# Stack loads of an attention stage: product-term slices moved by 13 transfers a round in place of 24, terms in another order

## The chip, the cores and the metric

The kernel runs on one core of one Trainium2 chip. The metric is the device time of one execution in microseconds (us). The kernel before the change took 1518.87 us, the median of 3 runs (1518.86 to 1522.41). A profile was taken of one execution; all rows below come from it.

## The reference, cut to what matters

The reference is a small language model tower over 8 sequences of 512 tokens with 128 features, in float32: an embedding and 8 layers of convolutions with layer norms, then one attention layer, then a mixture of experts. The change lies in the attention layer, which computes two softmax maps and subtracts one from the other:

```
q1 = heads(x @ Q1_w.T);  k1 = heads(x @ K1_w.T + K1_b)
q2 = heads(x @ Q2_w.T);  k2 = heads(x @ K2_w.T + K2_b)
a1 = softmax(einsum('bhqd,bhkd->bhqk', q1, k1) / 4)
a2 = softmax(einsum('bhqd,bhkd->bhqk', q2, k2) / 4)
o  = einsum('bhqk,bhkd->bhqd', a1 - lam * a2, v)        # 8 heads of 16 features
```

## The kernel before, in words

The program has three stages, one after the other: `tower` (embedding and convolutions), `attention` and `experts`. The attention stage handles the 8 sequences one after another as a pipeline of rounds. A round t has four groups g of 16 units u (`GROUPS`, `UNITS`); each engine's program is written out by hand, unit by unit, in its `step(t, g, par)`, and semaphores hold the engines together.

**How a score is computed.** TensorE multiplies bf16 operands here. Each of q1, k1, q2, k2 (index j = 0 to 3; even j is a query, odd j a key) is split into three bf16 planes, high, middle and low, whose sum is the float32 value. A product q times k is then the sum of six products of planes, the *terms* (high-high, high-middle, middle-high, middle-middle, high-low, low-high). Instead of six matmuls over the 16 features of a head, the planes are stacked along the partitions: `stack[par][j]` is a tile of 128 partitions (rows) x 8 heads x 512 tokens in bf16, 8 KB in each row. Rows `term_row(m, k)` to `+16` hold the plane that term k needs. One matmul over 96 rows (plus 2 rows with the negated row maxima and padding) then sums all terms (L786, `ps_e`). A first matmul over only the three largest terms, 48 rows, gives the maxima of the rows (L771, `ps_m`), which VectorE reduces (L1224). `par` is the round's parity: there are two sets of four stacks.

**How the stacks are filled.** The work for sequence t + 1 is done during round t. TensorE projects (L714), ScalarE writes q32 (the float32 value) and the high plane (L916, L917), VectorE or GpSimd takes the rest (L1174, L1035), ScalarE writes the middle plane (L922), GpSimd the low one (L1039); all three planes lie in `parts[:, j % 2, plane, :]`. The DMAs are all issued by SyncE (SP), in this order:

- `keep_parts(b, j)` (L632) waits until the planes are complete (L629) and writes them to the DRAM scratch `dram["parts"][j]`, 384 KB, plane by plane.
- `load_stack(b, j, par)` (L635 to L641) waits until that write has landed, then issues `TERMS` = 6 loads of 128 KB, one for each term: 16 rows of the stack (one for each feature d of a head) from the plane `(Q_PART, K_PART)[j % 2][k]`. In DRAM the 16 x 8 x 512 values of a plane are one contiguous block, 8 KB for each row of the stack.
- In every group the maxima of the group before go the same way: `mp` to DRAM (L671, 8 KB), a wait, and back into two rows of stacks 0 and 2 (L674, two transfers of 4 KB).

In round t, SP's order around the loads is the one below. SP runs it strictly in sequence: the last load waits for the write of plane set 3, and the maxima of group 2 (in `step` of group 3) come behind the last load.

```python
if g == 1:
    keep_parts(t + 1, 0); keep_parts(t + 1, 1)
if g == 2:                       # after the maxima of group 1
    keep_parts(t + 1, 2)
    load_stack(t + 1, 0, 1 - par); load_stack(t + 1, 1, 1 - par); load_stack(t + 1, 2, 1 - par)
    keep_parts(t + 1, 3)
    load_stack(t + 1, 3, 1 - par)
```

TensorE waits for all four stacks of sequence t at the top of round t (g = 0, u = 0), before its first `ps_m` matmul (in round 0 for stacks 0 and 1, and at u = 8 for 2 and 3). The first score matmul of the round waits for the maxima of the group before last. The stacks of sequence 0 are loaded before round 0, in `first()`.

Of the kernel before, what the change touches and what calls it, by code (L numbers as in the profile page):

```python
# [10 lines left out]
ALU = mybir.AluOpType  # L11
ACT = mybir.ActivationFunctionType
# [3 lines left out]
B, S, D = 8, 512, 128  # L16
# [406 lines left out]
HEADS, HD = 8, 16  # L423
# [1 line left out]
GROUPS = 4  # L425
UNITS = 16
TERMS = 6
Q_PART = (0, 0, 1, 1, 0, 2)
K_PART = (0, 1, 0, 1, 2, 0)
KT = TERMS * HD  # L430
KM = KT + 2
NR = 11
# [2 lines left out]
MAX_TERMS = 3  # L435
MAXIMA_AT = (KT, 0)
K_ROWS = (KM, 64 + MAX_TERMS * HD)

def term_row(m, k):  # L440

    return k * HD if m == 0 else (64 + k * HD if k < MAX_TERMS else (k - MAX_TERMS + 1) * HD)

def attention_constants(nc, ctx):
# [29 lines left out]
def attention(nc, io, X, H2, Z2, picks, picked, dram, consts, consts_in, passed, over):  # L475
# [7 lines left out]
    with ExitStack() as ctx:  # L483
# [23 lines left out]
        q32 = sb("q32", [P, S])  # L507
        rest = sb("rest", [P, S])
        parts = sb("parts", [P, 2, 3, S], BF16)
        stack = [[sb(f"stack{p}{j}", [P, HEADS, S], BF16) for j in range(4)] for p in range(2)]  # L510
# [49 lines left out]
        psB, psC = bank("psB"), bank("psC")  # L560
# [28 lines left out]
        loaded = [sem(f"loaded{j}") for j in range(4)]  # L589

        sp_passed, pool_passed, act_passed, dve_passed = passed
# [34 lines left out]
        @block.sync  # L626
        def _(sp):
            def keep_parts(b, j):
                sp.wait_ge(parts_ready, 4 * b + j + 1).then_inc(sp_passed, 1)  # L629
                if not (isinstance(b, int) and b == 0):  # L630
                    sp.wait_ge(loaded[j], 16 * TERMS * b).then_inc(sp_passed, 1)
                sp.dma_start(dram["parts"][j].rearrange("a p t -> p a t"), parts[:, j % 2]).then_inc(stored[j], 16)  # L632

            def load_stack(b, j, par):
                sp.wait_ge(stored[j], 16 * b + 16).then_inc(sp_passed, 1)  # L635
                if not (isinstance(b, int) and b < 2):

                    sp.wait_ge(smm_done, 4 * UNITS * (b - 1)).then_inc(sp_passed, 1)
                for k in range(TERMS):
                    part = (Q_PART, K_PART)[j % 2][k]  # L640
                    sp.dma_start(stack[par][j][term_row(j // 2, k):term_row(j // 2, k) + HD],  # L641
                                 dram["parts"][j, part].rearrange("(d h) t -> d h t", h=HEADS)
                                 ).then_inc(loaded[j], 16)

            def first():
                keep_parts(0, 0)
                keep_parts(0, 1)
                load_stack(0, 0, 0)
                keep_parts(0, 2)  # L650
                load_stack(0, 1, 0)
                keep_parts(0, 3)
                sp.wait_ge(stack_cleared, 4).then_inc(sp_passed, 1)
                load_stack(0, 2, 0)
                load_stack(0, 3, 0)
                sp.wait_ge(consts_ready, 2).then_inc(sp_passed, 1)
                for p in range(2):
                    for j in (1, 3):
                        sp.dma_start(stack[p][j][MAXIMA_AT[j // 2]:MAXIMA_AT[j // 2] + 2].rearrange("a h (n c) -> a (h n) c", c=P),
                                     ones[0:KM - KT, :].unsqueeze(1).to_broadcast([KM - KT, HEADS * QT, P])  # L660
                                     ).then_inc(ones_rows, 16)

            def step(t, g, par):
                if has(t, g, "Mprev"):

                    n, b, gg, flip = at(t, g, 1)
                    p = par ^ flip
                    sp.wait_ge(rows_ready, n + 1).then_inc(sp_passed, 1)
                    if not (isinstance(n, int) and n == 0):
                        sp.wait_ge(rows_loaded, 32 * n).then_inc(sp_passed, 1)  # L670
                    sp.dma_start(dram["rows"].rearrange("a u t -> u a t"), mp[:]).then_inc(rows_stored, 16)  # L671
                    sp.wait_ge(rows_stored, 16 * n + 16).then_inc(sp_passed, 1)
                    for m in range(MAPS):
                        sp.dma_start(stack[p][2 * m][MAXIMA_AT[m]:MAXIMA_AT[m] + 2, 2 * gg:2 * gg + 2, :],  # L674
                                     dram["rows"][:, 8 * m:8 * m + 8, :].rearrange("a (h q) t -> a h (q t)", h=2)
                                     ).then_inc(rows_loaded, 16)
                if has(t, g, "F"):
                    if g == 1:
                        keep_parts(t + 1, 0)
                        keep_parts(t + 1, 1)  # L680
                    if g == 2:
                        keep_parts(t + 1, 2)
                        load_stack(t + 1, 0, 1 - par)
                        load_stack(t + 1, 1, 1 - par)
                        load_stack(t + 1, 2, 1 - par)
                        keep_parts(t + 1, 3)
                        load_stack(t + 1, 3, 1 - par)

            run(sp, step, first)

        @block.tensor
        def _(pe):
# [39 lines left out]
            def step(t, g, par):  # L732
# [17 lines left out]
                for u in range(UNITS):  # L750
                    if has(t, g, "M"):
                        if (t, g) == (0, 0):
                            if u % 8 == 0:
                                for j in (0, 1) if u == 0 else (2, 3):
                                    pe.wait_ge(loaded[j], 16 * TERMS * (t + 1))
                            slots = (u,)
                        else:
                            if g == 0 and u == 0:
                                for j in range(4):
                                    pe.wait_ge(loaded[j], 16 * TERMS * (t + 1))  # L760
                            slots = (u, u + 1) if u % 2 == 0 else ()
                        if slots:
                            m = 4 * UNITS * t + UNITS * g + slots[-1]
                            if m >= 3:
                                pe.wait_ge(max_ready, m - 2)
                        for s in slots:
                            m = 4 * UNITS * t + UNITS * g + s
                            mp_, i = scores_at(t, g, s)
                            h, q = 2 * g + i // 4, i % 4
                            r = 64 * mp_  # L770
                            pe.matmul(ps_m[m % 3][:], stack[par][2 * mp_][r:r + MAX_TERMS * HD, h, q * P:(q + 1) * P],  # L771
                                      stack[par][2 * mp_ + 1][r:r + MAX_TERMS * HD, h, :], start=True, stop=True
                                      ).then_inc(mxmm_done, 1)
# [110 lines left out]
        def _(act):  # L884
# [21 lines left out]
            def split(b, j):  # L906

                n = 4 * b + j
                act.wait_ge(proj_done, n + 1)
                if not (isinstance(n, int) and n == 0):  # L910
                    act.wait_ge(rest_ready, n)
                if not (isinstance(n, int) and n < 2):
                    act.wait_ge(stored[j ^ 2], (16 * b if j < 2 else 16 * b + 16))
                bias = {"bias": kbias[:, j:j + 1]} if j % 2 else {}
                f = ACT.Identity if j % 2 else ACT.Copy
                act.activation(q32[:], psC[:], f, **bias)  # L916
                act.activation(parts[:, j % 2, 0, :], psC[:], f, **bias).then_inc(hi_ready, 1)  # L917

            def middle(b, j):
                n = 4 * b + j  # L920
                act.wait_ge(rest_ready, n + 1)
                act.activation(parts[:, j % 2, 1, :], rest[:], ACT.Copy).then_inc(mid_ready, 1)  # L922

            def values(b, par):
                act.wait_ge(v_done, b + 1)
# [75 lines left out]
        def _(pool):  # L1001
# [29 lines left out]
            def take_rest(b, j):  # L1031

                pool.wait_ge(hi_ready, 4 * b + j + 1).then_inc(pool_passed, 1)
                pool.wait_ge(parts_ready, 4 * b + j).then_inc(pool_passed, 1)
                pool.tensor_tensor(rest[:], q32[:], parts[:, j % 2, 0, :], ALU.subtract).then_inc(rest_ready, 1)  # L1035

            def low(b, j):
                pool.wait_ge(mid_ready, 4 * b + j + 1).then_inc(pool_passed, 1)
                pool.tensor_tensor(parts[:, j % 2, 2, :], rest[:], parts[:, j % 2, 1, :], ALU.subtract  # L1039
                                   ).then_inc(parts_ready, 1)  # L1040

            def first():
# [96 lines left out]
        def _(dve):  # L1139
# [29 lines left out]
            def take_rest(b, j):  # L1169
                n = 4 * b + j  # L1170
                dve.wait_ge(hi_ready, n + 1)
                if not (isinstance(n, int) and n == 0):
                    dve.wait_ge(parts_ready, n)
                dve.tensor_tensor(rest[:], q32[:], parts[:, j % 2, 0, :], ALU.subtract).then_inc(rest_ready, 1)  # L1174

            def first():
                for part in range(3):
# [731 lines left out]
```

## Time and profile before

| | |
|---|---|
| median of 3 runs | 1518.87 us (1518.86 to 1522.41) |
| the profiled execution | 1516.85 us |
| its span, first to last instruction | 1514.8 us |
| mean granted TensorE clock | 0.933 of full speed |
| TensorE, matmul | busy 1326.2 us (88%) |
| VectorE | 1005.4 us (66%) |
| ScalarE | 702.4 us (46%) |
| GpSimd | 534.7 us (35%) |
| loads of the stacks | 192 transfers of 128 KB |

The share of busy time is a mean over three stages; the attention stage lies from about 440 to 1100 us of the span. An engine's idle time is charged to what released it. SPq is the queue of SyncE, the engine that issues nearly all DMAs; the time of a row of SPq is from the start of its first issue to the end of its last one, not that of the transfers.
### The profile page before, as it was taken

Reading aid. Unit: us, or ns where it says so; the run is one execution under the profiler, and the core shown is the slowest. Engines: PE = TensorE matmul, PEld = TensorE weight load, DVE = VectorE, ACT = ScalarE, POOL = GpSimd, SP = SyncE. Lnnn points to the kernel's source line nnn. Section 1 sums busy time; section 2 is a strip of 40 time slices with the busy share of each in tenths; the row PEclk is TensorE's granted clock in tenths of the full one; section 3 lists DMA queues with packets and bytes.
Section 4 is the critical chain, followed back from the end, with each engine's and each line's share of the span. In section 5 each row is a group of like instructions: output and inputs, shape, how many; then the busy total and the mean of one; then the engine's idle time right before and its main releaser. Section 6 shows DMA issues by size and latency. Waiting matters only on the chain. (4 is left out here: it accounts for less than half of the span.)

```text
span 1514.8 us, 26460 instructions
## 1 busy us (share of the span) xinstructions
PE 1326.2 (88%) x8628; PEld 800.1 (53%) x8628; DVE 1005.4 (66%) x2235; ACT 702.4 (46%) x1330; POOL 534.7 (35%) x607
## 2 busy tenths in 40 slices
PE   6999999999965879787787979798489999999995
PEld 5999999999951223222222323222246665544442
DVE  6566666666563658777786868685347775577775
ACT  3433343334422558676675757576244444322221
POOL 2221122111212212366666666646100000277774
PEclk9999999999975789998999989899689999999998
DMA  7950000000006425171707070700078888567798
GB/s 219 405 217 1 0 0 0 0 0 0 1 1 127 84 44 106 33 136 34 147 32 129 28 125 28 120 8 10 0 260 288 285 282 282 188 186 185 188 183 95
DMA packets 99820, 168.80 MB, mean 111 GB/s; under 512 B 20143, under 2 KB 61494, under 8 KB 96534
## 3 DMA queue, kind: packets, MB, share of 16 engines
q1 hardware_dynamic: 90518, 152.18, 35.7%
q0 software_dynamic: 9216, 15.58, 6.8%
q8 instruction: 41, 0.67, 0.2%
q14 instruction: 45, 0.37, 0.1%
HBM read 95.97 MB, written 74.97 MB: 113 GB/s over the span
## 5 line engine op out<-in xcount | busy, mean ns | idle before, releaser
L1224 DVE TENSOR_REDUCE nm<-ps_m 128x1 f32<-128x512 f32 x512 | 336.2, 680 | 118.9 <-PE ps_m L771 116.7
L954 ACT ACTIVATE ex<-ps_e 128x512 f32<-128x512 f32 x512 | 295.7, 599 | 170.8 <-PE ps_e L786 163.7
L1823 POOL DMA_INDIRECT got<-expert_out,idx x144 | 141.4, 982 | 260.2 <-DMA expert_out<-yt 216.7
L786 PE MATMUL ps_e<-stack 98*128 98x512 bf16 (+1 forms) x512 | 200.3, 402 | 21.1 <-ACT ex L954 11.2
L209 PE MATMUL y<-conv_w,X 128*128 (+1 forms) x1536 | 183.3, 277 | 0.0
L771 PE MATMUL ps_m<-stack 48*128 48x512 bf16 x512 | 110.7, 415 | 81.8 <-DMA stack<-parts_scratch 64.7
L209 PE MATMUL y<-conv_w,hidden 128*128 (+1 forms) x1536 | 182.0, 275 | 0.0
L209 PEld LDWEIGHTS y<-conv_w,X 128*128 128x128 f32 x1536 | 178.0, 193 | 0.0
L209 PEld LDWEIGHTS y<-conv_w,hidden 128*128 128x128 f32 x1536 | 176.6, 192 | 0.0
L161 POOL TENSOR_TENSOR X<-X,gb 128x512 f32<-128x512 f32 x64 | 66.5, 1039 | 305.9 <-PE y L209 305.9
L1081 POOL DMA_INDIRECT dispatched<-R,sidx x144 | 142.7, 991 | 63.8 <-issue 48.8
L368 DVE TENSOR_REDUCE sumsq<-sq 128x4 f32<-128x512 f32 x128 | 87.7, 685 | 98.1 <-ACT sq L268 98.1
L786 PEld LDWEIGHTS ps_e<-stack 98*128 98x128 bf16 (+1 forms) x512 | 48.2, 98 | 197.2 <-ACT ex L954 124.6
L746 PE MATMUL ps_o<-ex,Vx 128*32 128x512 f32 x1024 | 143.3, 632 | 2.7 <-ACT ex L954 0.7
L268 ACT ACTIVATE sq<-y 128x512 f32<-128x512 f32 x128 | 76.5, 598 | 143.3 <-PE y L209 143.3
L771 PEld LDWEIGHTS ps_m<-stack 48*128 48x128 bf16 x512 | 25.7, 94 | 174.9 <-issue 97.4
L1682 ACT ACTIVATE act_g<-pg 128x512 f32<-128x512 f32 x66 | 39.4, 597 | 132.5 <-PE pg L1600 129.6
L380 DVE TENSOR_TENSOR z_tower<-y,rstd 128x512 f32<-128x512 f32 x128 | 88.5, 691 | 7.4 <-DVE rstd L374 0.3
L169 PE MATMUL t<-ident_t,z_tower 128*128 128x128 f32 x544 | 81.5, 273 | 4.1 <-DVE z_tower L362 2.3
L273 ACT ACTIVATE std<-sumsq,eps_tower 128x4 f32<-128x4 f32 x128 | 38.1, 297 | 99.0 <-DVE sumsq L368 99.0
L1702 DVE TENSOR_TENSOR hid<-pu,act_g 128x384 f32<-128x384 f32 x64 | 35.6, 556 | 70.1 <-ACT act_g L1656 70.0
L1650 ACT ACTIVATE xT<-px 128x384 f32<-128x384 f32 x128 | 56.1, 488 | 55.9 <-PE px L1560 55.7
(214 smaller groups left out, 1976.1 us busy)
## 6 DMA issues: line engine op xcount, KB each, us to landing
dispatched<-zrow SPq DMA_DIRECT2D x48, 512.0 KB, 5.5
stack<-parts_scratch SPq DMA_DIRECT2D x192, 128.0 KB, 4.7
rows<-dispatched SPq DMA_DIRECT2D x32, 768.0 KB, 5.2
expert_out<-yt SPq DMA_DIRECT2D x32, 768.0 KB, 3.8
gates_spread<-dense_gates SPq DMA_DIRECT2D x128, 128.0 KB, 3.6
parts_scratch<-parts SPq DMA_DIRECT2D x32, 384.0 KB, 2.7
wgu<-in_experts_gu SPq DMA_DIRECT2D x64, 128.0 KB, 2.0
wdn<-in_experts_down SPq DMA_DIRECT2D x64, 64.0 KB, 1.8
```

The source lines that it names most:

```text
L169: last = pe_.transpose(dst[:, q * P:(q + 1) * P], src[:, q, :], ident[:])
L209: last = pe_.matmul(ps_y[c % RING][:, q, :], src[:, s, q * P + t:q * P + t + P], W[:, layer, n, t, :], start=(t == 0), stop=(t == TAPS - 1))
L268: act.activation(sq[:, c % 2, :], ps_y[c % RING][:].rearrange("p q d -> p (q d)"), ACT.Square).then_inc(sq_ready, 1)
L368: dve.tensor_reduce(sumsq[:, c % RING, :], sq[:, c % 2, :].rearrange("p (q d) -> p q d", q=QT), AX.X, ALU.add).then_inc(sumsq_ready, 1)
L380: dve.tensor_tensor(z[:, c % RING], ps_y[c % RING][:], rstd[:, c % RING, :].unsqueeze(2).to_broadcast([P, QT, D]), ALU.mult).then_inc(z_re ...
L746: last = pe.matmul(ps_o[32 * j:32 * j + 32, :], Vx[p][:, c, 2 * gg + j % 2, :], ex[:, 4 * (c % 2) + j, :], start=(c == 0), stop=(c == QT - 1))
L771: pe.matmul(ps_m[m % 3][:], stack[par][2 * mp_][r:r + MAX_TERMS * HD, h, q * P:(q + 1) * P], stack[par][2 * mp_ + 1][r:r + MAX_TERMS * HD, ...
L786: pe.matmul(ps_e[u % 2][:], stack[p][2 * m_ + 1][0:K_ROWS[m_], h, c * P:(c + 1) * P], stack[p][2 * m_][0:K_ROWS[m_], h, :], start=True, st ...
L954: act.activation(ex[:, 4 * (c % 2) + u % 4, :], ps_e[u % 2][:], ACT.Exp, scale=float(HD) ** -0.5).then_inc(exp_done, 1)
L1081: pool.indirect_dma_start(dram["rows_x"], bass.IndirectOffsetOnAxis(ap=sidx[:, q, k:k + 1], axis=0), R[par][:, q, :], None, bounds_check=E ...
L1224: dve.tensor_reduce(nm[:, g % 2, col:col + 1], ps_m[m % 3][:], AX.X, ALU.max, negate=True).then_inc(max_ready, 1)
L1823: pool.indirect_dma_start(got[m % NG][:, k, :], None, dram["rows_y"], bass.IndirectOffsetOnAxis(ap=idx[:, m, k:k + 1], axis=0)).then_inc(g ...
```

## The change

The six loads of a stack become two to four loads (13 in place of 24 for the four stacks). `STACK_LOADS[j]` names for each load the first row and the planes of its neighbouring terms. To make planes neighbours, the key planes stand in another order in `parts` (`PLACE`: high at 1, middle at 2, low at 0), and the six terms stand in another order in the stack; the set of terms and the first three, which the maxima use, are as before. Where two neighbouring terms need the same plane, or planes 0, 1, 0, 1, the source is repeated by an outermost dimension of size 2 with step 0; for planes 0 and 2 it is sliced by an outermost dimension of size 2; planes 0 and 1 are sliced in the same way and adjoin in DRAM. The destination has 64, 32 or 16 rows. Bytes, waits and issue order are otherwise those of before. The counts of the semaphores `loaded[j]` follow.

```diff
-Q_PART = (0, 0, 1, 1, 0, 2)
-K_PART = (0, 1, 0, 1, 2, 0)
+PLACE = ((0, 1, 2), (1, 2, 0))
+STACK_LOADS = (((0, (0, 1, 0, 1)), (64, (0, 2))),
+               ((0, (1, 1)), (32, (2, 2)), (64, (0, 1))),
+               ((16, (1,)), (32, (0, 2)), (64, (0, 1)), (96, (0,))),
+               ((16, (2,)), (32, (0, 1)), (64, (1, 1)), (96, (2,))))
...
-                    sp.wait_ge(loaded[j], 16 * TERMS * b).then_inc(sp_passed, 1)
+                    sp.wait_ge(loaded[j], 16 * len(STACK_LOADS[j]) * b).then_inc(sp_passed, 1)
...
-                for k in range(TERMS):
-                    part = (Q_PART, K_PART)[j % 2][k]
-                    sp.dma_start(stack[par][j][term_row(j // 2, k):term_row(j // 2, k) + HD],
-                                 dram["parts"][j, part].rearrange("(d h) t -> d h t", h=HEADS)
+                image = dram["parts"][j].rearrange("a (d h) t -> (a d) (h t)", h=HEADS)
+                for row, spans in STACK_LOADS[j]:
+                    src = image[spans[0] * HD:(spans[0] + 1) * HD]
+                    if len(spans) == 2 and spans[0] == spans[1]:
+                        src = src.unsqueeze(0).to_broadcast([2, HD, HEADS * S])
+                    elif len(spans) == 2:
+                        src = dram["parts"][j].rearrange("a (d h) t -> a d (h t)", h=HEADS)[
+                            spans[0]:spans[1] + 1:spans[1] - spans[0]]
+                    elif len(spans) == 4:
+                        src = image[0:2 * HD].unsqueeze(0).to_broadcast([2, 2 * HD, HEADS * S])
+                    sp.dma_start(stack[par][j][row:row + len(spans) * HD].rearrange("p h t -> p (h t)"), src
                                  ).then_inc(loaded[j], 16)
...
-                act.activation(parts[:, j % 2, 0, :], psC[:], f, **bias).then_inc(hi_ready, 1)
+                act.activation(parts[:, j % 2, PLACE[j % 2][0], :], psC[:], f, **bias).then_inc(hi_ready, 1)
...
```

In the same way the middle and low planes (L922, L1039) and the two subtractions that read the high and middle planes (L1035, L1039, L1174) use `PLACE`, and TensorE's waits count `len(STACK_LOADS[j])` in place of `TERMS`.

## Rows read from the trace of the kernel before

**Rows 1.** The page: busy time, and the span in 40 slices.

```profile
PE 1326.2 (88%) x8628; PEld 800.1 (53%) x8628; DVE 1005.4 (66%) x2235; ACT 702.4 (46%) x1330; POOL 534.7 (35%) x607
...
DMA  7950000000006425171707070700078888567798
```

**Rows 2.** Waits: engine, line, releaser: us in total, times, longest.

```profile
PE ps_m L771 <- DMA stack<-parts_scratch: 64.7, 9, 8.6
...
SPq L635 <- DMA parts_scratch<-parts: 89.6, 9, 13.4
```

**Rows 3.** Timeline of PE: start us, us, instructions, [idle before <-releaser].

```profile
477.25 1.98 PE L771 MATMUL ps_m<-stack 48*128 48x512 bf16 x4 [8.21 <-DMA stack<-parts_scratch]
...
486.37 4.36 PE L771 MATMUL ps_m<-stack 48*128 48x512 bf16 x8 [4.17 <-DMA stack<-parts_scratch]
...
544.86 0.61 PE L771 MATMUL ps_m<-stack 48*128 48x512 bf16 x2 [8.55 <-DMA stack<-parts_scratch]
546.50 1.03 PE L786 MATMUL ps_e<-stack 98*128 98x512 bf16 x2 [1.03 <-DMA stack<-maxima_scratch]
...
613.73 0.61 PE L771 MATMUL ps_m<-stack 48*128 48x512 bf16 x2 [5.77 <-DMA stack<-parts_scratch]
...
979.00 0.61 PE L771 MATMUL ps_m<-stack 48*128 48x512 bf16 x2 [7.48 <-DMA stack<-parts_scratch]
```

**Rows 4.** Timeline of SP, before round 0 and in it: start us, us, issues.

```profile
462.94 3.18 SPq L641 DMA_DIRECT2D stack<-parts_scratch  x6
...
466.74 3.12 SPq L641 DMA_DIRECT2D stack<-parts_scratch  x6
...
472.40 8.27 SPq L641 DMA_DIRECT2D stack<-parts_scratch  x12
...
515.27 8.39 SPq L641 DMA_DIRECT2D stack<-parts_scratch  x18
523.85 0.38 SPq L632 DMA_DIRECT2D parts_scratch<-parts  x1
536.85 2.62 SPq L641 DMA_DIRECT2D stack<-parts_scratch  x6
539.66 0.32 SPq L671 DMA_DIRECT2D maxima_scratch<-mp  x1
544.86 0.53 SPq L674 DMA_DIRECT2D stack<-maxima_scratch  x2
```

**Rows 5.** Timeline of SP, the loads in round 1 and in round 6.

```profile
585.25 10.03 SPq L641 DMA_DIRECT2D stack<-parts_scratch  x18
...
948.98 8.39 SPq L641 DMA_DIRECT2D stack<-parts_scratch  x18
957.55 0.39 SPq L632 DMA_DIRECT2D parts_scratch<-parts  x1
971.01 2.62 SPq L641 DMA_DIRECT2D stack<-parts_scratch  x6
```

**Rows 6.** DMA view, 537 to 545 us: 6 stack loads and one maxima write.

```profile
GB/s 0 0 0 41 369 246 287 369 41 41 246 328 0 82 0 246 328 0 82 0 246 328 0 82 0 246 328 0 4 1 14 21 1 0 0 0 0 0 0 0
DMA packets 240, 0.80 MB, mean 99 GB/s; under 512 B 144, under 2 KB 144, under 8 KB 144
```

**Rows 7.** DMA view, 554.9 to 556.5 us: two maxima loads, outermost dimension 2.

```profile
DMA packets 8, 0.01 MB, mean 5 GB/s; under 512 B 4, under 2 KB 4, under 8 KB 8
...
stack<-maxima_scratch SPq DMA_DIRECT2D x2, 4.0 KB
```

**Rows 8.** A window in the tower, 128-row transfers: us, busy by engine, PEclk, DMA share, GB/s.

```profile
75.00:76.00 1.00, 1.00 (x11) 1.00 (x10) 0.60 (x3) 0.30 (x1) 0.00 (x0) 1.00 1.03 410
```

**Rows 9.** Windows around the first stall between rounds.

```profile
512.30:536.30 24.00, 23.41 (x124) 6.39 (x122) 18.42 (x34) 17.71 (x32) 3.34 (x3) 0.96 0.85 133
...
540.00:544.80 4.80, 0.00 (x0) 0.00 (x0) 0.00 (x0) 0.00 (x0) 0.00 (x0) 0.63 0.65 80
544.80:551.00 6.20, 5.11 (x17) 0.97 (x18) 2.58 (x4) 2.10 (x4) 0.00 (x0) 0.50 0.00 1
```

More of the change, by code:

```diff
@@ L437 @@
 K_ROWS = (KM, 64 + MAX_TERMS * HD)
-def term_row(m, k):
-    return k * HD if m == 0 else (64 + k * HD if k < MAX_TERMS else (k - MAX_TERMS + 1) * HD)
 def attention_constants(nc, ctx):
@@ L754, in step @@
                                 for j in (0, 1) if u == 0 else (2, 3):
-                                    pe.wait_ge(loaded[j], 16 * TERMS * (t + 1))
+                                    pe.wait_ge(loaded[j], 16 * len(STACK_LOADS[j]) * (t + 1))
                             slots = (u,)
@@ L759, in step @@
                                 for j in range(4):
-                                    pe.wait_ge(loaded[j], 16 * TERMS * (t + 1))
+                                    pe.wait_ge(loaded[j], 16 * len(STACK_LOADS[j]) * (t + 1))
                             slots = (u, u + 1) if u % 2 == 0 else ()
@@ L921, in middle @@
                 act.wait_ge(rest_ready, n + 1)
-                act.activation(parts[:, j % 2, 1, :], rest[:], ACT.Copy).then_inc(mid_ready, 1)
+                act.activation(parts[:, j % 2, PLACE[j % 2][1], :], rest[:], ACT.Copy).then_inc(mid_ready, 1)
             def values(b, par):
@@ L1034, in take_rest @@
                 pool.wait_ge(parts_ready, 4 * b + j).then_inc(pool_passed, 1)
-                pool.tensor_tensor(rest[:], q32[:], parts[:, j % 2, 0, :], ALU.subtract).then_inc(rest_ready, 1)
+                pool.tensor_tensor(rest[:], q32[:], parts[:, j % 2, PLACE[j % 2][0], :], ALU.subtract).then_inc(rest_ready, 1)
             def low(b, j):
                 pool.wait_ge(mid_ready, 4 * b + j + 1).then_inc(pool_passed, 1)
-                pool.tensor_tensor(parts[:, j % 2, 2, :], rest[:], parts[:, j % 2, 1, :], ALU.subtract
+                pool.tensor_tensor(parts[:, j % 2, PLACE[j % 2][2], :], rest[:], parts[:, j % 2, PLACE[j % 2][1], :], ALU.subtract
                                    ).then_inc(parts_ready, 1)
@@ L1173, in take_rest @@
                     dve.wait_ge(parts_ready, n)
-                dve.tensor_tensor(rest[:], q32[:], parts[:, j % 2, 0, :], ALU.subtract).then_inc(rest_ready, 1)
+                dve.tensor_tensor(rest[:], q32[:], parts[:, j % 2, PLACE[j % 2][0], :], ALU.subtract).then_inc(rest_ready, 1)
             def first():
```

## The prediction, made before the changed kernel was run

> **What bounds the kernel now.** I read the page first. TensorE is the busiest engine, 88% of the span, and the DMA row alternates between 7 and 0 in the attention slices [rows 1]: transfers come there in bursts, one in each round. Then the waits: TensorE lost 64.7 us in 9 waits for the stack loads, and SP 89.6 us in 9 waits for the write of the planes [rows 2]. The timelines place them. Two TensorE waits, 8.21 and 4.17 us, stand at the start of round 0; the other seven, 64.7 - 12.4 = 52.3 us together or 7.5 us each, stand at the top of rounds 1 to 7 (the first, second and last are shown) [rows 3]. In each, VectorE and ScalarE are idle too [rows 9]. So the end of the last stack load sets when a round starts, and each microsecond by which it moves, up or down, is a microsecond of the kernel until the stall is used up.
>
> What sets that end: SP issues 18 loads in 8.4 us, then the write of plane set 3 at 523.85, but the write has landed only at 536.85, when SP can issue the last 6 loads; TensorE resumes at 544.86 [rows 3, 4]. From the first issue to the resumption it is 29.6 us, and 30.0 us in the last of the seven [rows 3, 5]; I use 29.8. Of these, 21.6 lie ahead of the last six loads and 8.0 behind their issue. Issuing is not the limit, moving is. The six loads alone show the beat: 246, 328, 0, 82, 0 GB/s over slices of 0.2 us, that is 131 KB, one load, each 1.0 us [rows 6]. So 18 loads take 18.0 us and 3.6 us are latency and the plane write; six take 6.0 and 2.0 are latency. 131 GB/s with the engines mostly occupied (share 0.85 [rows 9]) is a third of the 410 GB/s that 128-row transfers reach [rows 8].
>
> **The change part by part.** *Fewer issues.* 11 issues go, of about 0.47 us each (18 took 8.39 us) [rows 4]. They ran ahead of the data; worth nothing by itself in a round, since the write of set 3 would only queue earlier behind the same backlog. *Planes in another order*: the same instructions on the same shapes, nothing. *Terms in another order*: matmuls of the same rows, nothing.
>
> *Shape of the transfers.* This decides. How many of the 16 engines does a transfer use? The six loads, outermost dimension 16, made 240 packets with the maxima write: 96 of 8 KB, which is 16 for each load, and 144 small ones, of which the loads' 96 semaphore increments are 16 for each load again; the remaining 48 are the maxima write, 32 of data and 16 increments [rows 6]. The two maxima loads, outermost dimension 2 on both sides, made 8 packets: for each, 2 of 2 KB and 2 increments [rows 7]. A transfer ends with as many increments as its outermost dimension had entries, up to 16. I read it as the number of engines that share it. In the change every load of two or four terms has a source whose outermost dimension is 2; only its destination counts 32 or 64 rows. No transfer of the trace has 2 on one side and 32 on the other, so this is the step most open to error; I take 2, the smaller. The Trainium skill, DMA: Bandwidth & Descriptors, section on why a DMA increments its semaphore by 16, says the same in general: the engine count is the largest up to 16 that divides the slowest dimension of both sides, on the lowest-numbered engines, and its rules for kernel authors warn of just such a leading broadcast. Rows 6 and 7 agree where both sides are equal.
>
> One engine at full speed moves 410 / 16 = 25.6 GB/s [rows 8], so an 8 KB packet takes 0.32 us. On two engines a load of 32 rows puts 16 packets on each, 5.1 us, and one of 64 rows 32 packets, 10.2 us, and all such loads queue on the same two engines if these are always the same. Count the packets on the busier engine. Stack 0: 32 + 16 = 48. Stack 1: 16 + 16 for the repeated planes; its last load (planes 0, 1) adjoins in DRAM, so it may be merged to 32 rows and spread on 16 engines, 2 packets each, or stay at 2 engines, 16 packets. I take 2, since the 8 KB packets show that the adjoining (h, t) dimensions were merged before [rows 6]. So 34. Stack 2: 1 + 16 + 2 + 1 = 20, stack 3 the same.
>
> Per round: 102 packets x 0.32 = 32.6 us instead of 18.0, plus the 3.6; then 20 x 0.32 = 6.4 instead of 6.0, plus 2.0. Together 44.6 us for 29.8: **+14.8 us in each of 7 rounds, 104 us.** The stall becomes some 22 us. What follows a stall keeps its place: the maxima of group 2 are issued behind the last load now as then (539.66, back at 546.50 [rows 3, 4]), about 1 us of wait as before. Behind the stall the granted clock is 0.50, the lower of its two levels, for 6.2 us, after an idle stretch [rows 9]; it is so already, and I add nothing.
>
> Start of round 0: stacks 0 and 1 were issued from 462.94, and TensorE began at 477.25, then waited for stacks 2 and 3 until 486.37 [rows 3, 4]. Now 82 packets, 26.2 us, and the plane write among them end near 492, and 40 more, 12.8 us, and another plane write near 506: **+20 us.** The plane writes use all engines, thus also the two loaded ones.
>
> Sum 124 us. Three costs that the trace does not show: (a) the 64-row load with both engines at one place of the destination memory. 16 rows at once ran at 131 GB/s however many engines tried, so two engines may be held to 0.5 us for a packet instead of 0.32: 0 to +5.8 us in each of 8 sequences, 0 to 46. (b) GpSimd's scatter in five rounds shares the two engines: 0 to 15. (c) the three loads of planes 0, 1 at two engines: 42 packets x 0.32 = 13.4 us for each of 8, 0 or 107. For (a) and (b) nothing near tells, and I take a quarter to a half, 16; for (c) 0. Together +140 against the profiled execution's 1516.85, which is 2 us under the median of the runs: **1659 us**. For (a) the Trainium skill, SBUF — State Buffer, section on the DMA port swizzle, puts rows p and p + 32 on one port, which would be the full 46.
>
> **The rivals.**
> 1. *Two engines also for the adjoining planes* (c). For: they are sliced by a leading dimension of 2. Against: the merge above. 1659 + 107 = 1766.
> 2. *Faster: the destination's rows decide, all 16 engines work.* A load of 32 or 64 rows then reaches more of the memory at once. The price: 128 rows ran three times as fast as 16 [rows 6, 8], so let 32 rows take the 1.0 us of 16. Then 3 + 3 + 4 = 10 us instead of 18 ahead of the last stack and 4 instead of 6 for it: 19.8 us instead of 29.8. It decides once the loads lie under 22.3 us, where TensorE is ready: the 52.3 us go, with some 2.5 us of half-speed work per round (5.11 us busy at a clock of 0.50 [rows 9]), 17 us, and 5 at the start: 1518.9 - 74 = 1445. The same sign comes out if each two-engine load takes another pair of engines. Against it: rows 6 and 7, if increments count engines. The Trainium skill's rule in the same page, to coalesce many small transfers, would speak for this case.
> 3. *No change*: all engines work, but the rate stays 131 GB/s; bytes are the same, so 29.8 us stay. 1519.
>
> **How the numbers follow.** Forecast (two engines, adjoining planes merged) 0.52; rival 1 0.26; rival 2 0.16; rival 3 0.04; a smaller loss, 1530 to 1600, since longer stalls let GpSimd and SP catch up or two loads overlap, 0.02. The forecast's own range is 1516.85 + 104 + 14 = 1635 to 1659 + 45 = 1704. The range of all holds the forecast and rival 1: 1605 to 1800. Faster by over 0.3% 0.16, within it 0.04, slower 0.80; 0.3% is about what a measurement of this kernel can tell from none.
>
> **What the profile after would show.** The increments: a DMA view of the loads of stack 0 would count 96 packets of 8 KB and 4 small ones, not 32. The GB/s in the burst about 51, the DMA share near 2/16 instead of 0.85. SP's last load issue 36 us behind the first (21.6 now), TensorE's seven waits near 22 us each, 150 to 160 us in all, and 505 us for the second start of round 0. The work between stalls unchanged: from a resumption to the next first load 40.4 us in round 1 [rows 3, 5]. I am wrong if the share stays high during the loads (rival 2 or 3), or if the engines' packets take much more or less than 0.32 us.

## The result and the profile after

The changed kernel took 1722.03 us (median of 4 runs, 1719.39 to 1726.47), the kernel before 1519.81 us beside it (4 runs): 1.133 of the time before, 95% interval 1.1302 to 1.1359, 202 us more. The forecast was 1659 us, range 1605 to 1800: the right side and the right place, 63 us short.

The page after, to read beside [rows 1]:

```profile
span 1724.4 us, 26372 instructions
...
PE 1329.1 (77%) x8628; PEld 800.3 (46%) x8628; DVE 1005.9 (58%) x2235; ACT 702.0 (41%) x1330; POOL 534.0 (31%) x607
...
DMA  8920000000121202021311202121004888856788
...
DMA packets 97739, 168.78 MB, mean 98 GB/s; under 512 B 18063, under 2 KB 59414, under 8 KB 94454
```

Every engine does the work of before (TensorE 1329.1 us, then 1326.2); 209.6 us of span are idle time. The DMA row no longer has the 7s of the bursts, although the bytes are the same. The bursts have become long and thin. The waits of TensorE and of SP say where the time went [rows 2]:

```profile
PE ps_m L777 <- DMA stack<-parts_scratch: 272.3, 9, 33.9
...
SPq L634 <- DMA parts_scratch<-parts: 183.1, 9, 24.5
```

The timeline of TensorE, beside [rows 3]: the two waits of round 0 and the first of the seven between rounds.

```profile
501.31 1.97 PE L777 MATMUL ps_m<-stack 48*128 48x512 bf16 x4 [33.26 <-DMA stack<-parts_scratch]
...
517.95 4.36 PE L777 MATMUL ps_m<-stack 48*128 48x512 bf16 x8 [11.68 <-DMA stack<-parts_scratch]
...
602.13 0.61 PE L777 MATMUL ps_m<-stack 48*128 48x512 bf16 x2 [33.86 <-DMA stack<-parts_scratch]
```

The seven are 272.3 - 33.26 - 11.68 = 227.4 us, 32.5 each where they were 7.5: 175 us more. The second start of round 0 moved from 486.37 to 517.95: 31.6 us. Together 206.7 of the 209.6. The timeline of SP, beside [rows 4], gives the length of one such load phase:

```profile
546.86 20.16 SPq L648 DMA_DIRECT2D stack<-parts_scratch  x9
567.20 0.75 SPq L631 DMA_DIRECT2D parts_scratch<-parts  x1
592.12 1.88 SPq L648 DMA_DIRECT2D stack<-parts_scratch  x4
...
602.14 0.52 SPq L680 DMA_DIRECT2D stack<-maxima_scratch  x2
```

From the first load to the last stack's it is 45.3 us (21.6 before), from there to TensorE's resumption 10.0 us (8.0 before): 55.3 us in place of 29.6. From that resumption to the first load of the next round it is 40.3 us, as forecast (40.4). Windows of the same phase (us, busy by engine, granted clock, DMA share, GB/s):

```profile
578.00:592.00 14.00, 0.00 (x0) 0.00 (x0) 0.00 (x0) 0.00 (x0) 0.00 (x0) 0.50 0.12 49
...
602.10:608.00 5.90, 4.78 (x16) 0.79 (x17) 2.58 (x4) 2.10 (x4) 0.00 (x0) 0.50 0.01 1
```

The first of these lines settles the main step. For 14 us nothing computes, everything waits for the DMA, and the DMA share is 0.12, two sixteenths, at 49 GB/s: two engines at full speed and fourteen with nothing to do. Clock and work behind the stall are as before (5.9 us at a granted 0.50, the lower level).

The increments say which loads these are. The packets under 512 B fell from 20143 on the page before to 18063, by 2080 or 260 for each of 8 sequences. Before, 24 loads made 24 x 16 = 384 increments. If four single loads and the three of the adjoining planes 0, 1 keep 16 and the six others have 2, it is 112 + 12 = 124, and 384 - 124 = 260. With 2 for the adjoining ones as well it would be 302.

### The profile page after: what moved, and what is told of

It reads as the page before. It is cut to its first block and busy times, and to the rows that moved or that the text cites. A ratio compares the mean times of both kernels' runs of the same rounds, so it can differ in the third digit from the quotient of the medians.

```text
span 1724.4 us, 26372 instructions
## 1 busy us (share of the span) xinstructions
PE 1329.1 (77%) x8628; PEld 800.3 (46%) x8628; DVE 1005.9 (58%) x2235; ACT 702.0 (41%) x1330; POOL 534.0 (31%) x607
## 2 busy tenths in 40 slices
DMA packets 97739, 168.78 MB, mean 98 GB/s; under 512 B 18063, under 2 KB 59414, under 8 KB 94454
## 5 line engine op out<-in xcount | busy, mean ns | idle before, releaser
L777 PE MATMUL ps_m<-stack 48*128 48x512 bf16 x512 | 111.7, 419 | 288.9 <-DMA stack<-parts_scratch 272.3
```

## The experiments

Each run is a variant of the changed kernel unless it says otherwise; each was timed beside the kernel before, and its ratio is to that timing. The range behind a ratio is its 95% interval.

**Order alone.** The new order of planes and terms, one load for each term (24).

```diff
-STACK_LOADS = (((0, (0, 1, 0, 1)), (64, (0, 2))),
-               ((0, (1, 1)), (32, (2, 2)), (64, (0, 1))),
...
+STACK_LOADS = (((0, (0,)), (16, (1,)), (32, (0,)), (48, (1,)), (64, (0,)), (80, (2,))),
+               ((0, (1,)), (16, (1,)), (32, (2,)), (48, (2,)), (64, (0,)), (80, (1,))),
...
```

> The new order of planes and terms with 24 loads of 16 rows. Theory (a load whose source has an outermost dimension of 2 runs on two DMA engines, and nothing else of the change costs time): as before, 1519 us within 5. Rival (the order itself makes late planes or slow reads): near 1722.

1520.16 us, 0.9986 of before (0.9972 to 1.0001). The order costs nothing that can be measured here; its rival is out.

**Adjoining planes together, nothing repeated** (19 loads).

```diff
+STACK_LOADS = (((0, (0, 1)), (32, (0, 1)), (64, (0,)), (80, (2,))),
+               ((0, (1,)), (16, (1,)), (32, (2,)), (48, (2,)), (64, (0, 1))),
+               ((16, (1,)), (32, (0,)), (48, (2,)), (64, (0, 1)), (96, (0,))),
+               ((16, (2,)), (32, (0, 1)), (64, (1,)), (80, (1,)), (96, (2,))))
```

> 19 loads: only the adjoining planes 0, 1 are loaded together, five loads of 32 rows; the others one term each. Theory: all run on 16 engines, 16 increments for each load; between 1445 (32 rows in the time of 16, the stall gone) and 1519 (the rate stays 131 GB/s). Rival (loads of 32 rows and 8 KB per row are slow as such, whatever their source): slower than 1519, by about 5/9 of the 202 us.

1493.21 us, 0.9818 (0.9796 to 0.9839). Loads of 32 rows are not slow; they are faster for their bytes. The page has 19503 packets under 512 B, 640 fewer than before: 5 loads fewer x 16 increments x 8 sequences, so the adjoining planes run on 16 engines.

**The 64-row load in two.** The change, but stack 0's first entry as two loads of adjoining planes.

```diff
-STACK_LOADS = (((0, (0, 1, 0, 1)), (64, (0, 2))),
+STACK_LOADS = (((0, (0, 1)), (32, (0, 1)), (64, (0, 2))),
```

> The change with its one 64-row load made as two loads of the adjoining planes 0, 1 (14 loads). Theory: stack 0 puts 16 + 2 + 2 = 20 packets on the busier engine in place of 48; 28 packets of 0.32 to 0.40 us are 9 to 11 us in each of 8 sequences, so 1722 - 72 to 90 = 1632 to 1650 us. Rival (large transfers are slow as such): 1722, as the number of bytes in loads of 32 rows or more is the same.

1628.98 us, 1.0705 (1.0676 to 1.0734): 93 us less than the change, just beyond the theory's 72 to 90, for one transfer more in 13. That is 11.6 us in each sequence or 0.42 us for each of the 28 packets. SP issued ten loads in 5.67 us here, where the nine of the change took 20.16 us:

```profile
532.48 5.67 SPq L648 DMA_DIRECT2D stack<-parts_scratch  x10
...
564.20 1.88 SPq L648 DMA_DIRECT2D stack<-parts_scratch  x4
```

**Interleaved: pairs as in the run before, but 16 outermost.** The 64-row load is two loads here too. The rows of a pair of terms lie feature by feature, in query and key stack alike, so the sum of the products is the same. The source of a repeat is then 16 x 2 in place of 2 x 16. (It has 15 loads, not the 14 of the expectation: the third and fourth term of the first map lie one behind the other, since the maxima need the third alone. So two of stack 0's terms are a plain load of the adjoining planes, and planes 2, 2 of stack 1 are two loads of 16 rows.)

```diff
-STACK_LOADS = (((0, (0, 1, 0, 1)), (64, (0, 2))),
-               ((0, (1, 1)), (32, (2, 2)), (64, (0, 1))),
+STACK_LOADS = (((0, (0, 1)), (32, (0, 1)), (64, (0, 2))),
+               ((0, (1, 1)), (32, (2,)), (48, (2,)), (64, (0, 1))),
...
+                planes = dram["parts"][j].rearrange("a (d h) t -> d a (h t)", h=HEADS)
+                adjoining = dram["parts"][j].rearrange("a (d h) t -> (a d) (h t)", h=HEADS)
...
+                    elif (j, row) == (0, 32):
+                        src = adjoining[0:2 * HD]
+                    elif spans[0] == spans[1]:
+                        src = planes[:, spans[0]].unsqueeze(1).to_broadcast([HD, 2, HEADS * S])
+                    else:
+                        src = planes[:, spans[0]:spans[1] + 1:spans[1] - spans[0]]
```

> 14 loads of 32 or 16 rows with the same planes repeated or sliced as in the change, but a pair of terms lies interleaved in the rows (feature outermost, 16, and the pair inside), in the query and the key stack alike. Theory: all loads on 16 engines, between 1445 and 1519 us, with 16 increments for each load. Rival (the repeat of a source or the size of a load costs): 1630 us or more.

1473.54 us, 0.9674 (0.9656 to 0.9692): 47 us faster than the kernel before, where the change is 202 us slower. 18991 packets under 512 B, 1152 fewer: 9 loads x 16 x 8. The run to compare it with is the one with the 64-row load in two, 1628.98 us: it has the same loads but for planes 2, 2 of stack 1, and is 155 us slower. So neither the repeat of a source nor a size of 32 rows is what costs; the outermost dimension of the source is. A load of 64 rows on 16 engines was not run. The timeline of its SP and windows of the same stretch:

```profile
516.03 6.68 SPq L649 DMA_DIRECT2D stack<-parts_scratch  x11
...
531.53 2.83 SPq L649 DMA_DIRECT2D stack<-parts_scratch  x4
```

```profile
516.00:531.50 15.50, 15.08 (x87) 4.46 (x87) 11.48 (x21) 12.24 (x23) 2.31 (x2) 1.00 0.94 204
...
538.50:545.00 6.50, 5.15 (x19) 1.23 (x20) 2.58 (x4) 2.31 (x5) 0.00 (x0) 0.60 0.01 1
```

The phase ahead of the last stack is 15.5 us in place of 21.6, at 204 GB/s and a share of 0.94. With the 3.6 us of latency and plane write off and 1.0 us for each of four single loads, seven 32-row loads took 7.9 us, 1.13 each: 32 rows in hardly more time than 16. That is the step on which the prediction's faster rival rested, and it is true; its other half, 16 engines, was not true of the change.

**One 64-row load alone on two engines**, in the version with 19 loads.

```diff
-STACK_LOADS = (((0, (0, 1)), (32, (0, 1)), (64, (0,)), (80, (2,))),
+STACK_LOADS = (((0, (0, 1, 0, 1)), (64, (0,)), (80, (2,))),
```

> As the run with 19 loads, 1493 us, but its two loads of the adjoining planes 0, 1 for stack 0 are the one 64-row load of the change, with a source of outermost dimension 2: the only load on two engines. Theory (only the longest queue counts): the two engines have 32 packets of 0.32 to 0.40 us, then 14 of 0.31 us of their own share of the other loads: 14 to 17 us beside the 14.6 us that the others need now, so 0 to 5 us for a sequence, 1493 to 1533. Rival (loads are served one after the other, so that each two-engine load adds its own 10 to 13 us): 1573 or more.

1589.97 us, 1.0448 (1.0424 to 1.0472): 97 us for one of 18 loads, some 21 of them from the rows that its two engines write (the pair of runs below). My theory for this run, that its packets pass beside the work of the others, fell. The windows show why:

```profile
534.00:546.00 12.00, 11.63 (x66) 3.08 (x66) 9.57 (x17) 9.05 (x17) 1.13 (x1) 1.00 0.97 155
547.00:557.00 10.00, 4.51 (x26) 0.99 (x25) 4.45 (x10) 3.59 (x7) 0.00 (x0) 0.98 0.13 47
```

The other loads do run beside it: share 0.97 for 12 us. But then two engines work alone for 10 us at 47 GB/s (share 0.13), which is time for some 30 packets of 8 KB each at 0.32 us, of the 46 that each of the two has. So in the shared 12 us they got rid of about as many as any other engine, 14 or 16. A packet takes 0.9 to 1.0 us while sixteen engines write 16-row loads and 0.31 us alone. The overlap is real but saves almost nothing. The rival's number (1573 or more) was right, its reason (one load after the other) was not.

**The same 32 packets as two loads of 32 rows**, then once more with the key stack's loads exactly as in the run above.

```diff
-STACK_LOADS = (((0, (0, 1, 0, 1)), (64, (0,)), (80, (2,))),
+STACK_LOADS = (((0, (0, 0)), (32, (1, 1)), (64, (0,)), (80, (2,))),
```

> The same 32 packets on two engines as in the run with one 64-row load, but as two loads of 32 rows (planes 0, 0 and 1, 1; the key stack takes planes 1, 2 twice instead), so that the two engines never write rows p and p + 32 at the same time. Theory with collisions in the 64-row load: 0.31 us for a packet in place of 0.40, so 3 us for a sequence or up to 23 us less than the run with one 64-row load. Rival (no collision): the same time within 5 us.

1570.58 us, 1.0321 (1.0284 to 1.0357). Here the key stack takes its planes as (1, 2), (1, 2), two loads in place of four singles, so this run does not settle it alone. The next two runs stand side by side:

> The run with planes 0, 0 and 1, 1 in two 32-row loads on two engines, but now with the key stack in four single loads, as in the run with one 64-row load: the two differ only in how the 32 packets of each of the two engines lie, rows r and r + 16 at a time against rows r and r + 32. Collision theory: 20 us less than the 64-row run (8 x 2.4). Rival (the 19 us between the earlier two runs came from the key stack's loads): the same within 5 us.

> The run with one 64-row load once more, to stand beside the run before it on the same chip: 1590 us within 5.

1571.22 us (1.0347, 1.0325 to 1.037) against 1592.58 us (1.0492, 1.0472 to 1.0512), on the same chip: 21.4 us, 2.7 for each sequence; the two intervals lie 1% apart. Two engines that write rows r and r + 32 at a time are slower than two that write r and r + 16. The two versions also differ in one transfer against two, which this pair does not separate; the trace of the change shows the same effect, at 33 and 53 GB/s, in the section below. The Trainium skill, SBUF — State Buffer, section on the DMA port swizzle, has rows 32 apart on one port; these runs agree.

**The write of plane set 3 earlier**, first in the kernel before.

```diff
-                        load_stack(t + 1, 2, 1 - par)
                         keep_parts(t + 1, 3)
+                        load_stack(t + 1, 2, 1 - par)
```

> The kernel before, with the write of plane set 3 issued ahead of the loads of stack 2. The data are the same; theory (the transfers bound the loads, SP's wait costs one latency): the gap of 2 us between the write's landing and the last stack's first packet goes, 7 x 2 = 14 us, 1506. Rival (the wait of SP, 13 us, is what holds the last stack): all 52 us go, 1467.

1492.09 us, 0.9813 (0.9785 to 0.984): 28 us less, twice the theory's 14, far from the rival's 52.

```profile
518.28 5.64 SPq L641 DMA_DIRECT2D stack<-parts_scratch  x12
524.11 0.38 SPq L632 DMA_DIRECT2D parts_scratch<-parts  x1
524.60 11.63 SPq L641 DMA_DIRECT2D stack<-parts_scratch  x12
```

```profile
543.63 0.61 PE L771 MATMUL ps_m<-stack 48*128 48x512 bf16 x2 [4.94 <-DMA stack<-parts_scratch]
```

From the first load to the resumption it is now 25.35 us, nearly all of it the 24 loads at 0.8 to 1.0 us each. The gain is all in TensorE's waits for the stacks, 37.5 us in place of 64.7. So the bubble was 4 us a round, not 2; how the write, its landing and the first packet of the next load share in it was not separated. The rest is bandwidth.

> The interleaved version, 1473.5 us, with the write of plane set 3 issued ahead of the loads of stack 2. Theory: the remaining stall of 1.2 us per round and about 1 us of waiting for the maxima go, as these no longer queue behind the last stack: 1455 to 1466. Rival (the last stack is no longer what a round waits for): 1473 within 4.

1472.26 us, 0.9677 (0.9653 to 0.97), against 1473.54 for the interleaved version: the same, so the theory fell. The wait for the stacks did go: in the interleaved version the seven between rounds were 8.1 us, here only one of them is left, 1.49 us. But TensorE now waits for GpSimd at its next step instead, 16.8 us in 6 waits (2.1 us in 1 in the interleaved version):

```profile
PE psC L702 <- POOL R L1135: 16.8, 6, 5.4
```

The interleaved version, with either order, is the fastest found, 47 us ahead of the kernel before and 248 us ahead of the changed one.

## Why the prediction was right, and where it was short

**What bounds the kernel**: right. The extra wait for the stacks, 175 us between rounds and 31.6 at the start, is 206.7 of the 209.6 us by which the span grew.

**Engines by the outermost dimension**: right, and shown from three sides: the count of increments (260 fewer per sequence), the share of 0.12 with nothing else moving, and the interleaved version, 155 us faster than the run that has nearly the same loads with 2 outermost. The trace of before had only transfers alike on both sides; with 2 on one side and 32 or 64 on the other, the smaller decided. The Trainium skill, DMA: Bandwidth & Descriptors, section on why a DMA increments its semaphore by 16, states this; the trace agrees.

**Adjoining planes merged**: right, by the same count, so rival 1 is out; that the time, 1722, lies nearer to its 1766 than to 1659 comes from the size of other terms. **Order of planes and terms**: nothing, as forecast; 1520.16 against 1521.02 us. That fewer issues are worth nothing by themselves was not tested.

**The sizes were short by 63 us.** By term:

| term, us | forecast | measured |
|---|---|---|
| first load to last stack's | 36.2 | 45.3 |
| last stack's to resumption | 8.4 | 10.0 |
| between rounds, x7 | +104 | +175 |
| second start of round 0 | +20 | +31.6 |
| collisions (a), each sequence | 0 to 5.8, with (b) 16 in all | 7.2 in round 0, 5.0 of it without the first packet |

The mis-sized term is the time of a packet: 0.32 us for each of the 102, with a part of (a) on top. It was short in three places.

*The 64-row load.* Two windows in which two engines work alone (share 0.13), the first in this load, the second in loads of 32 rows:

```profile
551.00:554.00 3.00, 2.93 (x20) 0.63 (x16) 2.33 (x5) 2.68 (x5) 0.88 (x1) 1.00 0.13 33
...
580.00:590.00 10.00, 0.00 (x0) 0.00 (x0) 0.00 (x0) 0.00 (x0) 0.00 (x0) 0.50 0.13 53
```

At 53 GB/s a packet takes 0.31 us, as forecast; at 33 GB/s it takes 0.50 us, which is what (a) had named as its bound. If each engine takes half of the rows, the two write rows r and r + 32 at a time in this load and r and r + 16 in the others, as in the pair of runs with the same key loads. By its packets the load ran from 548.6 to 566.0 in round 0, 17.4 us where the sum had 10.2: 7.2 of the 9.1 us by which the part up to the last stack was short. A packet took 0.56 us up to 562.2, the first one apart, and 0.35 from there; why the effect fades is open. The other rounds were much the same: the first 39 of the 102 packets had gone 21.4 to 23.0 us behind the first issue, in round 0 after 23.7. So (a) was due nearly in full, 5.0 of its 5.8 us, and the prediction took a quarter to a half of (a) and (b). That the pair of runs in the 19-load version shows only 2.7 us for it may be because wide loads slow the same packets there anyway; this is not shown.

*The first packet*, 2.2 of these 7.2 us. The DMA view from 547.5 to 551.5 us (slices of 0.1 us; a packet counts where it starts):

```profile
GB/s 358 338 338 338 369 338 348 338 297 113 164 0 0 0 0 0 0 0 0 0 0 0 0 0 0 0 0 0 0 0 0 0 0 0 0 164 0 0 164 0
```

The 164 in the slice at 548.5 are the load's first two packets, one on each engine, 1.7 us after the issue at 546.86, as before the change. The next pair starts only at 551.1: each of the first took 2.5 us. In round 2 it was 2.2 us, in the other rounds 0.9 to 1.3. The cause is open.

*Packets beside wide loads*, for which the sum had no term. Three packets on each of the two engines took 2.0 us together around 568 us, and behind the last stack's issue at 592.12 the packets of the first 2 us took 0.6 us each in the mean; there the part was 10.0 us in place of 8.4.

The scatter of GpSimd (b) is hardly anything: its packets are in rounds 2 to 6, where the phase from first load to resumption took 54.1 to 56.2 us, and in rounds 0 and 1, which have none, it took 55.3 and 53.8.

## What to carry to other kernels

Before merging transfers, write down the outermost dimension of both sides: a repeat or a slice by 2 in front leaves two of sixteen engines, and fewer, larger transfers come out 13% slower. Put the repeat inside (16 x 2 in place of 2 x 16), which here needs the same row order in both operands, and the merge pays 3%. In a profile, the sign of two engines at work is a wait for a DMA with a DMA share of 0.12; and do not count on a narrow transfer to hide beside wide ones, since its packets slow down with the rest.

## What the runs showed of the hardware that was not expected

- A load of 32 rows on 16 engines takes 1.13 us, one of 16 rows 1.0 us, at 8 KB a row: rows of the destination are nearly free up to 32.
- Two engines alone move 8 KB packets at 47 to 55 GB/s; in company with fourteen others on 16-row loads each packet takes 0.9 to 1.0 us. Where the two write rows r and r + 32 at a time, it is 33 GB/s.
- Nine issues took SP 20.16 us with the 64-row two-engine load at the head and 5.67 us for ten without it. In the run with that load alone, SP was not held up in this way (13 issues in 6.15 us), so it is not that load by itself; nor is the load needed, as before round 0 of the run without it four small issues took SP 10.45 us (2.85 in the kernel before). What holds SP was not found. In the change it cost nothing in this phase, since the two engines had a packet in hand without a gap.
- In the interleaved version TensorE waits 1.17 us for the stacks at the start of round 1, and the granted clock averages 0.60 over the 6.5 us behind it; in rounds 2 to 4 (waits of 0.3 to 0.7 us) it is 0.74, in round 5 (2.98 us) 0.52. Before, it was 0.50 and 0.53 in rounds 1 and 2. The shorter stall bought back part of the clock.
